# A small attention and a norm moved into the slots of a group-sum loop, with key rows loaded by broadcast

## What was changed

The two stages become one block, `sums_and_attention`. On each engine the small attention and the norm are a generator, which is advanced once per pass of the tile loop; `pace.to(n)` says from which pass on a step may be issued. The loop makes 8 passes before tile 0, so the projections of q, k and v are issued ahead of it. Heads are projected two at a time, over 128 columns of the weights, and the norm's long instructions are cut into four.

The left half of each total is copied by ScalarE and the right half by VectorE. There are two sum buffers in PSUM instead of three, since the attention takes the other banks. The keys of the destinations are stored to memory once, and in `attend_once` SyncE loads them back, broadcast over 126 partitions, in ten loads of 8 tiles, so that TensorE no longer spreads keys in the sum loop. The weights are loaded one turn earlier, and in the convolution the totals are cleared ahead of the column sums.

```diff
+class Pace:
+    def __init__(self):
+        self.n = 0
+    def to(self, n):
+        while self.n < n:
+            self.n += 1
+            yield
...
+def sums_and_attention(nc, c, s, x1_d, sums_d, keys, room, w, o, n, acc):
...
+        total = [room[0:SLOTS, 2 * D * u:2 * D * (u + 1)].bitcast(F32) for u in range(P)]
+        sum_p = [pb(f"sum_p{u}", [SLOTS, 2, 512]) for u in range(2)]
+        bank_a, bank_b, bank_c, bank_d = (pb(f"bank_{m}", [128, 512]) for m in "abcd")
+        spare = (bank_b, bank_c, bank_d)
...
+            @block.sync
+            def _(sp):
+                sp.dma_start(h[:, :], x1_d[0:MAXN, :]).then_inc(S["loaded"], 16)
+                def body(at):
+                    if x := at(-1):
+                        p = x.par
+                        sp.wait_ge(left_total, x.num + 1)
+                        sp.wait_ge(total_ready, x.num + 1)
+                        sp.dma_start(sums_d[ds(SLOTS * place(x), SLOTS), :], total[p][:, :]).then_inc(total_out[p], 16)
+                unrolled(body, AHEAD, BEHIND, P)
+                for u in range(P):
+                    sp.wait_ge(total_out[u], 16 * (T // P))
...
+                def body(at):
+                    if x := at(7):
+                        p = x.par
+                        if x.again():
+                            pool.wait_ge(right_ready, x.num - P + 1)
+                        g.indirect_dma_start(rows[p][:, :], None, x1_d,
+                                             bass.IndirectOffsetOnAxis(column(s.val_row, x), 0)) \
+                            .then_inc(rows_in[p], 16)
...
+                def attention():
+                    pace = Pace()
+                    norm.pe_sums(pe)
+                    pe.wait_ge(w.loaded, w.all)
...
+                    pe.wait_ge(S["loaded"], 16)
+                    for k in range(KC):
+                        t_.transpose(bank_b[:, k * MAXN:(k + 1) * MAXN], h[:, k * 128:(k + 1) * 128], c.ident[0:MAXN, 0:MAXN])
...
+                    for m in range(MC):
+                        last = t_.transpose(bank_b[:, 256 + m * 128:256 + (m + 1) * 128], w.proj[:, m, :], c.ident[:, :])
+                    last.then_inc(S["h_turned"], 1)
+                    yield from pace.to(2)
+                    pe.wait_ge(S["h_kept"], 1)
...
+                    project(w.wq, bank_c, 0, (0, 1))
+                    yield from pace.to(3)
+                    project(w.wq, bank_c, 0, (2, 3)).then_inc(S["q_ready"], 1)
+                    yield from pace.to(4)
+                    project(w.wk, bank_d, 0, (0, 1))
+                    yield from pace.to(5)
+                    project(w.wk, bank_d, 0, (2, 3)).then_inc(S["k_ready"], 1)
+                    for k in range(KC):
+                        yield from pace.to(6 + k // 2)
+                        last = t_.matmul(bank_b[0:MAXN, 0:D], h_t[:, k * MAXN:(k + 1) * MAXN], w.wv[:, k, :],
+                                         start=(k == 0), stop=(k == KC - 1))
+                    last.then_inc(S["v_ready"], 1)
+                    for odd in range(2):
+                        yield from pace.to(8 + odd)
...
+                        if odd:
+                            pe.wait_ge(S["diag_ready"], 1)
+                        else:
+                            pe.wait_ge(S["q_kept"], 1)
+                            pe.wait_ge(S["k_kept"], 1)
+                            pe.wait_ge(S["half_made"], 1)
+                        for j, sq in enumerate((q_sq, k_sq)):
+                            for at, a in enumerate(HEADS):
+                                if a % 2 == odd:
+                                    last = t_.matmul(bank_a[0:MAXN, j * H + at:j * H + at + 1], sq[lanes(a), nodes(a)],
+                                                     half[lanes(a), :], start=True, stop=True)
+                        last.then_inc(S["diag_ready"], 1)
+                    for i in range(8):
+                        yield from pace.to(10 + i)
+                        if i == 0:
+                            pe.wait_ge(S["v_kept"], 1)
...
+                        features(i, q_t if i < 4 else k_t)
+                    for k in range(KC):
+                        yield from pace.to(18 + k)
+                        norm.pe_row(pe, k)
...
+                    yield from pace.to(22)
+                    pe.wait_ge(S["features_kept"], 8)
+                    pe.wait_ge(S["peaks_seen"], 1)
...
+                    for i in range(H * MC):
+                        yield from pace.to(24 + i // 8)
+                        last = t_.transpose(spare[i // 8][:, (i % 8) * MAXN:(i % 8 + 1) * MAXN],
...
+                            pe.wait_ge(S["outer_kept"], len(fills()))
+                        for m in range(MC):
+                            i = at * MC + m
+                            last = t_.matmul(spare[a // 4][0:MAXN, (a % 4) * W1:(a % 4 + 1) * W1],
+                                             qf_t[:, i * MAXN:(i + 1) * MAXN], kv[:, i, :],
+                                             start=(m == 0), stop=(m == MC - 1))
+                        if at % 4 == 3:
+                            last.then_inc(S["mixed_ready"], 1)
+                    yield from pace.to(45)
+                    pe.wait_ge(S["attn_ready"], 2)
+                    for k in range(KC):
+                        last = t_.transpose(bank_d[:, k * MAXN:(k + 1) * MAXN], attn[:, k * 128:(k + 1) * 128],
+                                            c.ident[0:MAXN, 0:MAXN])
+                    last.then_inc(S["attn_turned"], 1)
+                    for k in range(KC):
...
+                    yield from pace.to(55)
+                    pe.wait_ge(S["out_kept"], 1)
+                    pe.wait_ge(S["picks_made"], 1)
+                    t_.matmul(bank_c[:, 0:D], own_row[:, :], out[:, :], start=True, stop=True)                         .then_inc(S["wide_ready"], 1)
+                few = attention()
+                def body(at):
+                    if x := at(0):
+                        p, b = x.par, x.num % 2
+                        pe.wait_ge(group_ready, x.num + 1)
+                        pe.wait_ge(left_carried, x.num + 1)
+                        if x.num >= 2:
+                            pe.wait_ge(left_total, x.num - 1)
+                        t_.matmul(sum_p[b][:, 0, 0:HALF], group[p][:, :], rows[p][:, 0:HALF],
+                                  start=True, stop=True).then_inc(left_ready, 1)
+                        pe.wait_ge(right_carried, x.num + 1)
+                        if x.num >= 2:
+                            pe.wait_ge(total_ready, x.num - 1)
+                        t_.matmul(sum_p[b][:, 1, 0:HALF], group[p][:, :], rows[p][:, HALF:D],
+                                  start=True, stop=True).then_inc(right_ready, 1)
+                    next(few, None)
+                unrolled(body, AHEAD, BEHIND, P)
+                for _ in few:
+                    pass
...
+            @block.scalar
+            def _(act):
...
+                def attention():
+                    pace = Pace()
+                    yield from pace.to(2)
+                    norm.act_deviation(act)
+                    for k in range(KC):
+                        yield from pace.to(8 + k - k // 3)
+                        norm.act_high(act, k)
+                    for i in range(8):
...
+                        yield from pace.to(11 + i)
+                        f = qf if i < 4 else kf
+                        act.wait_ge(S["features_ready"], i + 1)
+                        a_.copy(f[:, (i % 4) * 512:(i % 4 + 1) * 512], spare[i % 3][0:MAXN, :])                             .then_inc(S["features_kept"], 1)
+                    def exps(j, f, b, done):
...
+                        act.wait_ge(S["biases"], j + 1)
+                        for a in (2 * b, 2 * b + 1):
+                            last = a_.activation(f[:, a * M:(a + 1) * M], f[:, a * M:(a + 1) * M], ACT.Exp,
+                                                 bias=bias[:, j * H + a:j * H + a + 1])
+                        last.then_inc(done, 1)
+                    for b in range(4):
+                        yield from pace.to(19 + b)
...
+                few = attention()
+                def body(at):
+                    if x := at(0):
+                        p, b = x.par, (x.num - 1) % 2
+                        act.wait_ge(rows_in[p], 16 * (x.turn + 1))
+                        act.wait_ge(left_ready, x.num)
+                        a_.copy(rows[p][0:1, 0:HALF], sum_p[b][0:1, 0, 0:HALF]).then_inc(left_carried, 1)
+                        act.wait_ge(right_ready, x.num)
+                        a_.copy(rows[p][0:1, HALF:D], sum_p[b][0:1, 1, 0:HALF]).then_inc(right_carried, 1)
+                    if x := at(-1):
+                        p, b = x.par, x.num % 2
+                        act.wait_ge(left_ready, x.num + 1)
+                        act.wait_ge(total_out[p], 16 * x.turn)
```

(144 more changed lines are left out.)

454 lines of the change are left out of this document (219 added, 235 removed).

## What the kernel has to compute

```python
x1 = _layernorm(x + _L0_gnn_ref(x, batch0, edge_index, L0_gnn_W))
...
xn = _batchnorm(x, norm1_g, norm1_b)
msg = xn[edge_index[0]]
agg = jax.ops.segment_sum(msg, edge_index[1], num_segments=N)
agg = agg / jnp.maximum(deg, 1.0)[:, None]
conv_out = jax.nn.relu(agg @ W_conv + b_conv)
...
u = jnp.einsum('bhnd,md->bhnm', t, proj)
...
qf = phi(q, True)
kf = phi(k, False) * mask[:, None, :, None]
kv = jnp.einsum('bhnm,bhnd->bhmd', kf, vm)
z = 1.0 / (jnp.einsum('bhnm,bhm->bhn', qf, kf.sum(axis=2)) + KEPS)
attn = jnp.einsum('bhnm,bhmd->bhnd', qf, kv) * z[..., None]
attn = attn.transpose(0, 2, 1, 3).reshape(B, MAXN, D) @ Wo
h_attn = attn[batch, pos]
return _batchnorm(conv_out + h_attn + h, norm2_g, norm2_b)
```

## The kernel as it stood

| | us |
|---|---|
| median of 3 runs | 1803.6 (1797.61 to 1805.06) |
| profiled execution | 1790.54 |
| its span | 1788.8 |

### Its profile

One profiled execution on the slowest core, in us unless ns is written; L12 is line 12 of the kernel. 1 busy time (PEld: TensorE's weight loads), 2 busy tenths in 40 slices (PEclk: granted clock), 3 DMA queues, 4 the chain that ended last, 5 costly groups with the idle time before them and its releaser, 6 DMA issues. The chain is left out here.

```text
span 1788.8 us, 25370 instructions
## 1 busy us (share of the span) xinstructions
PE 1600.0 (89%) x7087; PEld 1092.5 (61%) x7087; DVE 1167.1 (65%) x2827; ACT 849.8 (48%) x2200; POOL 1010.5 (56%) x903
## 2 busy tenths in 40 slices
PE   5999999999999499899999996697969999997987
PEld 4778777888878255455555553576547777774222
DVE  4556557652222289898999997466426666666886
ACT  2332233211111078787888887354224444443776
POOL 0037778777777577777777773674012222223980
PEclk9999999999999699999999998899679999998998
DMA  4355345545444388977777773698013333332998
GB/s 134 117 155 151 96 116 148 149 103 136 124 125 128 113 236 250 261 224 217 233 234 229 222 234 120 235 367 325 3 39 114 114 115 120 113 115 82 302 310 254
DMA packets 149462, 306.82 MB, mean 172 GB/s; under 512 B 41394, under 2 KB 43930, under 8 KB 149316
## 3 DMA queue, kind: packets, MB, share of 16 engines
q1 hardware_dynamic: 76372, 147.17, 27.0%
q0 software_dynamic: 61792, 137.55, 26.5%
q10 hardware_dynamic: 11160, 20.48, 3.7%
HBM read 209.66 MB, written 102.99 MB: 175 GB/s over the span
## 5 line engine op out<-in xcount | busy, mean ns | idle before, releaser
L1754 POOL DMA_INDIRECT v_total<-group_sums,d_sum_row x80 | 86.2, 1078 | 272.9 <-PE v_turned_p L1802 199.6
L633 ACT COPY a_kv<-a_k_p 125x512 f32<-125x512 f32 x80 | 46.8, 586 | 385.3 <-PE a_k_p L256 385.3
L867 DVE TENSOR_TENSOR a_lo<-a_turned_p,a_hi 128x500 fp32r<-128x500 f32 x80 | 54.2, 677 | 204.6 <-ACT a_hi L638 204.6
L462 POOL DMA_INDIRECT nodes_without_edges<-node_i,a_empty_at x80 | 98.2, 1228 | 140.5 <-issue 140.5
L1001 PE MATMUL b_q_p<-s_wq_whole,b_whole 128*126 128x512 f32 x320 | 152.9, 600 | 0.0
L254 PE MATMUL a_v_p<-a_wv_hi,a_hi 128*125 128x512 f32 x320 | 136.6, 427 | 0.0
L254 PE MATMUL a_k_p<-a_wk_hi,a_hi 128*125 128x512 f32 x320 | 130.5, 408 | 5.4 <-issue 3.5
L254 PE MATMUL v_conv_p<-n_w_hi,v_hi 128*125 128x512 f32 x320 | 132.2, 413 | 1.6 <-DVE y L1855 1.3
L256 PE MATMUL a_k_p<-a_wk_hi,a_lo 128*125 128x512 f32 x320 | 127.8, 399 | 0.0
L255 PE MATMUL a_k_p<-a_wk_lo,a_hi 128*125 128x512 f32 x320 | 127.6, 399 | 0.0
L255 PE MATMUL a_v_p<-a_wv_lo,a_hi 128*125 128x512 f32 x320 | 126.8, 396 | 0.0
(11 more groups left out here) (363 smaller groups left out, 4463.9 us busy)
## 6 DMA issues: line engine op xcount, KB each, us to landing
key_value_rows<-a_kv SPq DMA_DIRECT2D x80, 448.0 KB
group_sums<-g_total SPq DMA_DIRECT2D x80, 252.0 KB
a_xn<-in_x SPq DMA_DIRECT2D x80, 224.0 KB
v_x<-x_rows SPq DMA_DIRECT2D x80, 224.0 KB
f_x<-x_rows SPq DMA_DIRECT2D x80, 224.0 KB
out<-y ACTq DMA_DIRECT2D x40, 448.0 KB
a_keys<-in_src SPq DMA_DIRECT2D x16, 312.5 KB, 3.8
a_keys<-in_dst SPq DMA_DIRECT2D x16, 312.5 KB, 3.9
```

The source lines that it names most:

```text
L462: g.indirect_dma_start(filler_d, bass.IndirectOffsetOnAxis(empty_at[:, t:t + 1].bitcast(U32), 0), c.node_i[:, t:t + 1], None, bounds_check ...
L1754: g.indirect_dma_start(total[p][:, :], None, sums_d, bass.IndirectOffsetOnAxis(s.sum_row[:, x.num:x.num + 1], 0), bounds_check=T * SLOTS - ...
```

## Measured

New time over old: 0.9845, so faster.

The changed kernel takes 1772.7 us (median of 4 runs, 1766.8 to 1776.5) against 1800.6 us (4 runs, 1794.3 to 1805.1). The ratio is 0.9845 with a 95% interval of 0.9801 to 0.9888: 28 us faster, about half of the 52 us that were forecast. The profiled execution took 1766.8 us, its span is 1765.0 us.

What follows compares the result with a forecast made beforehand. DMA was taken to bound the sum loop at 1.43 us per tile; 14 + 80 x 1.43 + 3 + 5 = 136 us against 190.6, less 2 us for keys, gains about 52 of 1803.6: 1752 us, between 1738 and 1774.

Steps and rivals of the forecast that it cites:

- The loop is bound by DMA at 1.43 us per tile: Sum loop: DMA share 0.98 at 351 GB/s sets about 1.43 us per tile; added attention work stays below that on average.
- The lead-in, forecast at 14 us: Projections ahead of tile 0: 19 us before, some 14 with q and k halved, against 4.7 us to first sums.
- Tiles and tail, forecast 119 and 3 us: Sum loop and its end: 80 tiles at 1.43 us plus 5 us overrun, then 3 us for the tail.
- 5 us of overrun: Sum loop: passes with features or exponentials exceed 1.43 us, some 5 us in all.
- part of the lead-in given back by the tiles gathered meanwhile: Block start: eight tiles gathered during the projections return part of the 9 us more; no size given.
- The rival, engines that hold each other up at 2.2 us per pass: Sum loop: fixed-order engines wait on each other; stage 193 us, kernel 1808 us; chance of slower 0.02.
- The edge attention, forecast 0 to 3 us longer: Edge attention: broadcast keys add 5.1 MB, with DMA at 7 tenths and PE at 9; costs 0 to 3 us.

## Review

### Why the prediction was right in its direction and forecast twice the gain

The forecast was 1752 us, between 1738 and 1774; measured were 1772.7 us. The main cause of the 28 us gained: the small attention and the norm no longer stand alone behind the sums. From the last sum matmul to the convolution there were 72.9 us, during which DMA moved next to nothing; now there are 7.1 us, the drain of the last stores. Of these 65.8 us, 30.9 us came back inside the same block: 20.8 us ahead of the first tile and 10.1 us in the tiles, so that the stage went from 191.9 to 157.0 us. With all attention steps put back behind the loop and everything else kept, the stage took 179.5 us and the kernel 1795.2 us (0.9951 of before, interval 0.9917 to 0.9985, against 0.9845 for the whole change). So the overlap is worth 22.5 us, by the medians (1795.2 against 1772.7) and by the profiles of the stage (179.5 against 157.0) alike. The rest is 5 us by the medians and 12.4 us by the profiles: some 6 us are the boundary between the two blocks, which is gone, and the other 7 us are shorter attention steps, in part because the feature matmuls found a clock of 1.00 there and 0.50 in the one profile of the kernel before.

Point by point:

- **The loop is bound by DMA at 1.43 us per tile: right.** With the attention taken out of the passes, and with the key matmuls gone and the copy split, 80 tiles took 114.3 us, as before, with DMA at 0.99. Moving the keys off TensorE sped nothing up by itself; that it made the room which the attention needed was not tested. The carry from one tile to the next is a second limit close by: most passes last 1.22 us, and a wait for gathered rows in some of them makes it 1.43 us on average.
- **The lead-in, forecast at 14 us: 25.5 us, the largest mis-sized term.** The forecast halved the q and k projections, because their instructions were halved, and so counted 5 of their earlier 10.1 us. They took 14.1 us. A matmul with 128 columns of weights took 222 ns where one with 64 took about 107 ns at the same clock of 0.50 (35 of them between 1256.25 and 1260 us), and PEld was busy all the time. Half as many instructions, each twice as long: 7.09 and 7.04 us. The Trainium skill, page "TensorE: Matmul & The Clock Gate", section "LDWEIGHTS (loading the stationary operand)", says that a load's time goes by its columns. By that rule two heads in one load save nothing, and the traces agree: 222 ns for 128 columns against 107 ns for 64 at half clock, and 119 ns (1.90 us for 16) against 61 ns (3.90 us for 64) at or near full clock. With the 128 columns cut into two halves that write to partitions 0 to 63 and 64 to 127, the same projections took 3.68 and 2.90 us, the lead-in 15.4 us and the stage 146.3 us (15.5 and 147.4 us in a second profile). The Trainium skill, page "TensorE: Matmul & The Clock Gate", section "Part 3: Packing small matmuls — row/col tiling", says that matmuls which use fewer than 128 columns of weights can run at the same time in different parts of the array; the trace agrees, with 58 ns per instruction at half clock against 107 ns where all wrote to partitions 0 to 63.
- **The clock in the lead-in.** The forecast took the earlier stage's low-clock durations for q, k and v, in which the clock rose half way. Here it stayed at 0.50 from before the block to 1162 us, through 14 us of merged projections, and the v product took 6.08 instead of 3.60 us. These 2.5 us and the 9 us of q and k are the 11.5 us that the lead-in lacked. With the halves side by side, the clock rose during the projections, and v took 3.60 us. What makes it rise is not shown; these are two clocks that went with two forms of the same work.
- **Tiles and tail, forecast 119 and 3 us: 124.4 and 7.1 us.** The eight feature passes are 2.07 us long, at PE 100% and DMA 0.76, and the row products nearly so; that was foreseen as 5 us of overrun and is 10. Against the loop without attention steps, the changed one was 6.0 us behind after the first 14 passes and 9.6 us after 30. The forecast had part of the lead-in given back by the tiles gathered meanwhile; nothing of it shows, since PE, not DMA, binds the first passes. The 3 us for the tail were too few for the drain of the stores and the block boundary.
- **A risk that no term had: the clock falls in the feature passes.** In a run with the very same block, whose only edit was a later load of weights, the clock stood at 0.57 from 1160 to 1200 us, a feature pass took 3.90 us, and the stage 171.9 us. The profiled run of the changed kernel is the fastest of its four (1766.8 us, mean clock 0.959; the others 1772 to 1776.5 us at 0.950 to 0.954). Whether the others lost their time in the feature passes is not shown: the second profile of the kernel with the halves side by side had them at full clock, at a mean of 0.949, and lost its time in the last norm.
- **The rival, engines that hold each other up at 2.2 us per pass: not what happened.** The mean pass was 1.56 us. With the attention counted from tile 0, the lead-in fell to 5.3 us and the kernel to 1766.1 us (1762.4 to 1781.2), but the profiled run spent 36 us at a clock of 0.53, and its 80 tiles took 154.7 us. So it is not shown that this start is better than the one eight passes earlier.
- **The edge attention, forecast 0 to 3 us longer: 6.8 us longer (and 6 to 11 us in all seven profiles with the change's code there), cause open.** Two suspects fell. With the weights loaded one turn later the first transpose came 3.5 us sooner and the stage lasted as long. With a tenth of the broadcast keys DMA fell from 0.89 to 0.78, PE stayed at 92.86 of 100 us, and the stage was no shorter. The difference stands in the first 40 tiles, 282.0 us before and 288.5 us in the changed kernel, 4.3 us of it ahead of the first tile's column sum. The second 40, with nearly all of the broadcast loads, took 225.1 us before and 225.2 to 225.7 us in all the others. There is only one profile of the kernel before, so part of it may be chance, as 4 us in the sort and up to 18 us in the last norm are, between profiles of kernels that do not differ there.
- **Not in the forecast: the convolution starts 3 us sooner.** Its first matmul comes 8.3 us behind the block's start instead of 11.6 us, which fits the totals being cleared ahead of the column sums; no run isolates it.

The sum of it: the forecast had 54 us less in this stage and 2 us more elsewhere; the profiles have 34.9 less and 11.1 more, the medians 28 less in all. The measured median lies 1.3 us inside the upper end of the range, and it took some luck with the clock: the run with the same sum block and the clock low in its feature passes took 1785.2 us. The mechanism of the gain was right; the serial lead-in was sized too short.

### What to carry to other kernels

Work that is put into the slots of a DMA-bound loop was free here only in passes that stayed below the loop's pace, and what is issued ahead of the first pass is serial: count it at the low clock that the trace shows after the block boundary. Halving the number of matmuls saved nothing, since each took twice the columns of weights; two halves that write to different partitions did save. And judge such a change by its stage, with the granted clock beside it: another stage's scatter of 18 us, which went with its clock, hid 10 us.

### What the hardware showed that was not expected

- The granted clock stayed at 0.50 although PE was busy without a gap from 1143.2 to 1162 us, 14 us of it in merged projections, 64 instructions with a 128-column load each. It rose in the last microsecond of the v product of 512 columns.
- It fell back from 1.00 without a gap in PE, just ahead of the first 64x64 feature matmul, in two of the profiles (0.53 over 36 us, 0.57 over 40 us), and stayed at 1.00 in four others with the same passes. In the kernel before it fell there too, from 1.00 in the v product to 0.50 from 1275 to 1295 us, but there PE had stood idle for 3.3 us ahead of the one-column matmuls. What decides it is open.
- 64-column matmuls whose outputs alternate between partitions 0 to 63 and 64 to 127 take 58 ns per instruction at a clock of 0.50, against 107 ns where all wrote to the same partitions.
- The untouched last stage took 149.2 us at a mean granted clock of 0.94 and 167.5 us at 0.80, with six profiles between them nearly in the same order. Whether the clock is the cause or follows from waits for DMA is open.
